# Query and key stacks copied directly within SBUF, with the key copies on ScalarE's queue, in an eight-core two-layer attention kernel

## The chip, the cores and the metric

The kernel runs on all 8 cores of one Trainium2 chip. The batch of 64 sequences is split over the cores, eight each, and the cores don't talk to one another. The metric is the time of one execution on the device, in microseconds, of the slowest core.

## The reference

Two transformer layers are computed on `x` of 64 x 128 x 256, with a context of the same shape:

```python
x = x + attention0(layernorm(x), ctx, mask)      # 16 heads of 16, biases, boolean mask
x = x + ffn0(layernorm(x))                       # weights rounded to -1, 0, 1; 256 -> 1024 -> 256
x = x + attention1(layernorm(x), ctx, lengths)   # keys beyond a length are masked
x = x + ffn1(layernorm(x))                       # base + the adapter, of 8, whose autoencoder
                                                 # reconstructs the sequence with the least loss
# attention: scores = q k^T / 4 for each head, softmax over the keys, times v, times w_o
```

## The kernel before

**Tiling.** A core takes its eight sequences as four pairs (`p` = 0 to 3) of 128 tokens each, so a tile has 256 tokens (`T`). Layers are `l` = 0 and 1. All four pairs go through layer 0's attention and feed-forward part, then layer 1's, and neighbouring pairs and layers overlap.

**Attention of one pair.** `keys` and `queries` are matmuls into one PSUM bank each. To keep precision with fp16 matmuls, each result is written as two fp16 halves into `packed[l][j]` (`j` = 1 for keys, 0 for queries): `high` on ScalarE (ACT) writes the rounded value and `low` on VectorE (DVE) the remainder. In `packed` a partition is a pair (dimension of the head, head of eight). For the scores, the 16 dimensions of a head have to lie in partitions of their own, with the heads side by side in the row. These are the stacks `qs` and `ks`: 64 rows (twice high and low of the 16 dimensions, arranged differently for keys and queries) of 8 KB each, a row 64 for the mask or the length, and two more rows for the maxima. There are three buffers of each (`NR`), used in turn by the eight uses (layer, pair).

`scores l p j` (eight steps for a pair) writes 512 scores a row into one of two banks, and `maximum` on DVE takes the row maxima. `max_high`, `max_low` and `turn_max` pack them, and `maxima`, four small DMAs of SyncE (SP), puts them into `qs`. `scores_t` then computes the transposed scores with the maxima subtracted, `exps` on ACT exponentiates them, `mix` multiplies by the values into bank V, `turn_out`, `invert`, `scale_out` and `turn_back` normalise, `output` multiplies by `w_o`, and `add_att` adds the result to `x`.

**Stacks through DRAM.** SP's `spill l j p` waits for both halves and writes `packed` (256 KB) to a DRAM scratch `scr`. `stack l j p` waits for the landing of the spill and reads it back: two DMAs of 256 KB for a key stack, one of 512 KB for a query stack. The key stack's step also sends row 64, from a DRAM row of zeros (`const_dram`) or of lengths (`len_dram`). `scores l p 0` waits for all of them.

**Order.** There is no dynamic scheduling. Five tables (`SP_ORDER`, `POOL_ORDER`, `ACT_ORDER`, `DVE_ORDER`, `PE_ORDER`) list each engine's steps, and each step waits on semaphores of its own. An engine that waits holds up everything behind it. Other steps named below: `quantise 0` to `7` (DVE) round the weights of the first feed-forward part (0 to 3 for `w1`, 4 to 7 for `w2`), after `sum_weights` on ACT and a sum on GpSimd (POOL) have found their scale; `bias_q` (DVE) adds the bias to the queries in PSUM; `values0` (DVE) copies the values; `turn` transposes the normalised `x`, and `copy_xT` (ACT) copies it from PSUM.

## Time and profile before

| | before |
|---|---|
| median of 3 runs | 242.36 us (241.62 to 243.12) |
| the profiled execution, its own time | 241.99 us |
| its span on the slowest core (core 7) | 240.2 us |
| spans of the eight cores | 235.8 to 240.2 us |
| TensorE (PE) busy | 214.5 us, 89% |
| PE weight loads | 170.1 us, 71% |
| DVE busy | 178.8 us, 74% |
| ACT busy | 152.9 us, 64% |
| POOL busy | 71.9 us, 30% |
| DMA queue of SP | 23.95 MB, 37.9% of the 16 DMA engines' time |

The span runs from a core's first instruction to its last. The time of the execution is 1.8 us longer than the span of the slowest core. Busy times leave out the issuing of DMAs.

### The profile page before, as it was taken

To read this page: it belongs to the slowest core of one execution; us is meant where nothing else is said; L and a number is where in the kernel's file an instruction comes from. 1 tells how busy PE (TensorE), PEld (TensorE's weight loads), DVE (VectorE), ACT (ScalarE), POOL (GpSimd) and SP (SyncE) were. 2 spreads that over 40 slices of the span, in tenths; PEclk is the share of its full clock that TensorE was granted. 3 is DMA by queue.
4 is the path that set the end of the run, shared out by engine and by line. 5 is a ranking of instruction groups with operands and counts; after the bars stand their busy time and mean duration, and the time that the engine had idled before them with its cause. 6 is when DMAs were issued, how large, how long until landed. Compare 5 with 4: busy or idle time off the path is not lost.

```text
span 240.2 us, 5715 instructions; the slowest of 8 cores (235.8 to 240.2 us)
## 1 busy us (share of the span) xinstructions
PE 214.5 (89%) x2100; PEld 170.1 (71%) x2100; DVE 178.8 (74%) x492; ACT 152.9 (64%) x363; POOL 71.9 (30%) x91
## 2 busy tenths in 40 slices
PE   0486757999899999999999999899999999979994
PEld 0365525677688788888889898688788777757772
DVE  6434569979979987666968487887999966966851
ACT  8846331556748366474694891765898698596930
POOL 7880100535453522053353352201101411403000
PEclk9999999999999999999999999999999999999999
DMA  4994967485844545413106205414710210212011
GB/s 114 249 281 152 232 190 167 116 280 157 220 118 112 147 108 125 91 44 91 44 4 168 57 1 136 117 47 99 165 23 3 70 43 5 66 44 54 16 46 44
DMA packets 23135, 25.50 MB, mean 106 GB/s; under 512 B 8106, under 2 KB 20900, under 8 KB 22084
## 3 DMA queue, kind: packets, MB, share of 16 engines
q1 hardware_dynamic: 22724, 23.95, 37.9%
q0 software_dynamic: 384, 1.18, 1.8%
q8 instruction: 17, 0.28, 0.5%
q14 instruction: 10, 0.08, 0.1%
HBM read 19.75 MB, written 5.25 MB: 104 GB/s over the span
## 4 chain that ended last, share of the span: by engine, by line
PE 76%; DMA 8%; SPq 5%; DVE 4%; ACT 4%; issue 2%; DVEq 0%; ACTq 0%
PE psum L1308 6%; PE psum L1320 6%; PE psum L1244 6%; PE psum L1343 6%; PE psum L1294 6%; PE psum L1370 5%; PE psum L1356 5%; PE psum L1232 5%; PE psum L1334 5%; PE psum L1278 5%; DMA ctxT<-in_ctx 5%; PE psum L1255 5%; PE psum L1261 4%; DMA qs<-scr 3%; PE psum L1214 3%; PE psum L1397 3%
## 5 line engine op out<-in xcount | busy, mean ns | idle before, releaser
L791 ACT ACTIVATE pT<-psum 128x512 f32<-128x512 f32 x64 | 36.2, 595 | 27.5 <-PE psum L1294 27.4
L1004 DVE TENSOR_REDUCE mx<-psum 128x4 f32<-128x512 f32 x64 | 42.2, 680 | 7.5 <-PE psum L1278 7.2
L854 ACT ACTIVATE dif<-dif 128x256 f32<-128x256 f32 x64 | 25.8, 408 | 5.1 <-DVE dif L1108 5.0
L1108 DVE SCALAR_TENSOR_TENSOR dif<-psum,small,xT 128x256 f32<-128x256 f32 x64 | 26.5, 476 | 3.4 <-PE psum L1370 3.4
L697 POOL TENSOR_TENSOR hhl<-work,hhl 128x512 f16<-128x512 f32 x16 | 18.6, 1162 | 25.2 <-ACT hhl L823 25.1
L1278 PE MATMUL psum<-ks,qs 65*128 65x128 f16 x256 | 24.2, 219 | 0.0
L1294 PE MATMUL psum<-qs,ks 67*128 67x128 f16 x256 | 23.5, 219 | 0.0
L665 POOL TENSOR_TENSOR rstd<-veps,mhalf 128x2 f32<-128x2 f32 x16 | 11.3, 708 | 40.5 <-DVE veps L921 40.4
L1294 PEld LDWEIGHTS psum<-qs,ks 67*128 67x128 f16 x256 | 18.4, 98 | 6.6 <-ACT pT L791 0.8
L1278 PEld LDWEIGHTS psum<-ks,qs 65*128 65x128 f16 x256 | 18.4, 97 | 6.6 <-issue 1.0
L719 ACT ACTIVATE xn<-xr,shift,rstd 128x256 f32<-128x256 f32 x32 | 17.6, 595 | 5.5 <-DVE shift L936 5.4
L1244 PE MATMUL psum<-xT,wq 128*128 128x256 f32 x64 | 17.3, 418 | 2.5 <-DVE packed L984 1.8
L1232 PE MATMUL psum<-ctxT,wk 128*128 128x256 f32 x64 | 17.3, 418 | 1.7 <-DMA ctxT<-in_ctx 1.7
L1308 PE MATMUL psum<-pT,v 128*32 128x128 f32 x512 | 17.3, 276 | 1.1 <-ACT pT L791 1.1
L1255 PE MATMUL psum<-wv,ctxT 128*128 128x256 f32 x64 | 15.6, 387 | 1.7 <-DMA bvb<-in_bv 0.8
L1035 DVE STREAM_TRANSPOSE otok<-psum 128x256 f32<-128x256 f32 x32 | 12.3, 424 | 5.8 <-PE psum L1308 5.8
L1320 PE MATMUL psum<-wo,attT 128*128 128x256 f32 x64 | 15.7, 388 | 1.0 <-issue 0.7
L1356 PE MATMUL psum<-xT,wd1s 128*128 128x256 f32 x64 | 15.8, 389 | 0.7 <-ACT xT L766 0.7
L1334 PE MATMUL psum<-xs,w1q 128*128 128x256 f16 x128 | 16.3, 273 | 0.0
L1244 PEld LDWEIGHTS psum<-xT,wq 128*128 128x128 f32 x64 | 12.6, 208 | 4.9 <-DVE packed L984 2.1
L1261 PE MATMUL psum<-hide,veil 128*128 128x512 bf16 x32 | 12.2, 383 | 4.2 <-DMA qs<-scr 2.2
L1308 PEld LDWEIGHTS psum<-pT,v 128*32 128x32 f32 x512 | 13.0, 109 | 4.1 <-ACT pT L791 1.6
(125 smaller groups left out, 450.9 us busy)
## 6 DMA issues: line engine op xcount, KB each, us to landing
scr<-packed SPq DMA_DIRECT2D x16, 256.0 KB, 2.3
ks<-scr SPq DMA_DIRECT2D x16, 256.0 KB, 4.2
qs<-scr SPq DMA_DIRECT2D x8, 512.0 KB, 5.0
xr<-in_x SPq DMA_DIRECT2D x4, 256.0 KB, 3.1
ctxT<-in_ctx SPq DMA_DIRECT2D x4, 256.0 KB, 5.8
dif<-in_w1t SPq DMA_DIRECT2D x1, 1024.0 KB, 8.5
hhl<-in_w2t SPq DMA_DIRECT2D x1, 1024.0 KB, 11.1
qs<-mrows SPq DMA_DIRECT2D x64, 2.0 KB
```

What stands on the lines that cost most here:

```text
L791: nc.scalar.activation(pT[:, j], XB[j % 2][:], ACT.Exp, scale=SCALE).then_inc(exp_done[l].sem, 1)
L1004: nc.vector.reduce_max(mx[:, l, b, 2 * s + half::4], SB[j % 2][:].rearrange("p (a t) -> p a t", a=4), AX.X).then_inc(max_done[l].sem, 1)
L1108: ins = nc.vector.scalar_tensor_tensor(out=dif[:, e % 4, k], in0=bank[f"rec{e}"][:, k * T:k * T + T], scalar=bd2s[:, e, k:k + 1], in1=xT3[ ...
L1232: ins = nc.tensor.matmul(dst[:, m * T:m * T + T], wk[l][:, k, m * P:m * P + P], ctxT[:, p, k * T:k * T + T], start=(k == 0), stop=(k == KD ...
L1244: ins = nc.tensor.matmul(dst[:, m * T:m * T + T], wq[l][:, k, m * P:m * P + P], src[:, k], start=(k == 0), stop=(k == KD - 1))
L1255: ins = nc.tensor.matmul(dst[:, b * D:b * D + D], ctxT[:, p, k * T + b * P:k * T + b * P + P], wv[l][:, k], start=(k == 0), stop=(k == KD ...
L1278: ins = nc.tensor.matmul(S[:, a * P:a * P + P], qs[0:MASK_ROW + 1, r, h, t0:t0 + P], ks[0:MASK_ROW + 1, r, h, t0:t0 + P], start=(l == 1), ...
L1294: ins = nc.tensor.matmul(X[:, a * P:a * P + P], ks[0:ROWS, r, h, t0:t0 + P], qs[0:ROWS, r, h, t0:t0 + P], start=(l == 1), stop=(l == 1 or ...
L1308: ins = nc.tensor.matmul(V[32 * a:32 * a + 32, n * P:n * P + P], v2[l][:, b, n // 2 * UH + 2 * a + n % 2], pT[:, 4 * b + n, a * P:a * P + ...
L1320: ins = nc.tensor.matmul(dst[:, b * D:b * D + D], attT[:, l, b, k], wo[l][:, k], start=(k == 0), stop=(k == KD - 1))
L1334: ins = nc.tensor.matmul(dst[:, m * T:m * T + T], w1q[:, k, f0:f0 + P], xs16[:, part, k], start=(n == 0), stop=(n == 2 * KD - 1))
L1356: ins = nc.tensor.matmul(dst[:, m * T:m * T + T], wd1s[:, k, e0:e0 + 2].rearrange("p e r -> p (e r)"), xT3[:, p % 2, k], start=(k == 0), s ...
```

## The change

- The scratch `scr` and the step `spill` are gone. A stack is copied from `packed` in SBUF into `qs` or `ks` in SBUF.
- A copy moves one half to 16 rows: 16 x 8 pieces of 1 KB, 128 KB. Each half stands in the stack twice, so a step has two copies and a stack four.
- The query copies (`stack l p part`) are SP's. The key copies (`key_stack l p part`) are issued by ACT on its own queue. Part 0 waits for the high half alone, part 1 for the low half.
- Row 64 of `ks` is a step of its own on SP, `key_row l p`, with a semaphore of its own (`row_landed`). `stacked` now counts the copies of one side (queries or keys) of a layer.
- `high l j p` waits until the four copies of the pair before have landed, where it waited for the spill of the pair before.
- All five order tables are new.

```diff
-            def spill(l, j, p):
-                ((k_high if j else q_high)[l]).done(sp, p)
-                ((k_low if j else q_low)[l]).done(sp, p)
-                sp.dma_start(scr[l][j][p].rearrange("part d (h n) -> (d h) part n", h=UH),
-                             packed[l][j][:].rearrange("p part m t -> p part (m t)")).then_inc(scr_written[l][j], 16)
-            def stack(l, j, p):
-                dst = (ks if j else qs)[:, ring(l, p)]
-                rows_of = dst.rearrange("r h t -> r (h t)")
...
-                sp.wait_ge(scr_written[l][j], 16 * (p + 1))
-                if not j:
-                    sp.dma_start(rows_of[0:MASK_ROW], scr[l][0][p].rearrange("part d n -> (part d) n").unsqueeze(1)
-                                 .to_broadcast([2 * HD, 2, H * T])).then_inc(stacked[l][p], 16)
-                    return
-                for c in range(2):
-                    sp.dma_start(rows_of[2 * HD * c:2 * HD * c + 2 * HD], scr[l][1][p].rearrange("part d n -> d part n"))\
-                        .then_inc(stacked[l][p], 16)
+            def stack(l, p, part):
+                dst = qs[:, ring(l, p)]
+                if before(l, p, NR):
+                    last, pair = before(l, p, NR)
+                    st_ready[last].done(sp, pair)
+                ((q_low if part else q_high)[l]).done(sp, p)
+                for n in range(2):
+                    r0 = (2 * part + n) * HD
+                    sp.dma_start(dst[r0:r0 + HD].rearrange("d (h m) t -> d h (m t)", m=KD),
+                                 packed[l][0][:, part].rearrange("p m t -> p (m t)")).then_inc(stacked[l][0], 16)
...
+            def key_stack(l, p, part):
+                dst = ks[:, ring(l, p)]
+                if before(l, p, NR):
+                    last, pair = before(l, p, NR)
+                    st_ready[last].done(act, pair)
+                ((k_low if part else k_high)[l]).done(act, p)
+                for n in range(2):
+                    r0 = (2 * n + part) * HD
+                    nc.scalar.dma_start(dst[r0:r0 + HD].rearrange("d (h m) t -> d h (m t)", m=KD),
+                                        packed[l][1][:, part].rearrange("p m t -> p (m t)")).then_inc(stacked[l][1], 16)
...
             def high(l, j, p):
...
-                    act.wait_ge(scr_written[l][j], 16 * p)
+                    act.wait_ge(stacked[l][j], 64 * p)
...
             def scores(l, p, j):
...
-                    pe.wait_ge(stacked[l][p], 64 if l or p < NR else 48)
+                    for side in range(2):
+                        pe.wait_ge(stacked[l][side], 64 * (p + 1))
+                    if l or p < NR:
+                        pe.wait_ge(row_landed[l][p], 16)
```

DVE's order before, from the scale of the first weights (L892) to the first maxima (L1004): the low halves of the second pair's keys (L979) and queries (L984), the values (L994) and the rounding of `w1` (L897, L899) come first.

```order
L892 TENSOR_SCALAR gam<-gam 128x1
L895 RECIPROCAL gam<-gam 128x1
L979 SCALAR_TENSOR_TENSOR packed<-psum,small,packed 128x256 x2
L994 TENSOR_TENSOR v_0<-psum,bvb 128x16x16 x2
L984 TENSOR_TENSOR packed<-psum,packed 128x512
L897 TENSOR_SCALAR dif<-dif,gam 128x2048
L899 TENSOR_SCALAR dif<-dif 128x2048
L1004 TENSOR_REDUCE mx<-psum 128x4 x2
```

The same stretch in the changed kernel (L897 is the scale, L1009 the maxima):

```order
L897 TENSOR_SCALAR gam<-gam 128x1
L900 RECIPROCAL gam<-gam 128x1
L902 TENSOR_SCALAR dif<-dif,gam 128x2048
L999 TENSOR_TENSOR v_0<-psum,bvb 128x16x16 x2
L904 TENSOR_SCALAR dif<-dif 128x2048
L984 SCALAR_TENSOR_TENSOR packed<-psum,small,packed 128x256 x2
L972 SCALAR_TENSOR_TENSOR psum<-anyb,small,psum 128x256 x2
L1009 TENSOR_REDUCE mx<-psum 128x4 x2
```

The second pair's `bias_q` (L972) has moved in ahead of the first maxima, and its `low` of the queries out, behind them.

PE's order from the first layer's second queries (L1244) to the first scores (L1261 and L1278), before, and then in the changed kernel (L1249, L1266 and L1286):

```order
L1244 MATMUL psum<-xT,wq 128x256 x4
L1232 MATMUL psum<-ctxT,wk 128x256 x4
L1255 MATMUL psum<-wv,ctxT 128x256 x8
L1261 MATMUL psum<-hide,veil 128x512
L1278 MATMUL psum<-ks,qs 128x128 x4
```

```order
L1237 MATMUL psum<-ctxT,wk 128x256 x4
L1219 MATMUL psum<-ident,xn 128x128 x4
L1260 MATMUL psum<-wv,ctxT 128x256 x4
L1249 MATMUL psum<-xT,wq 128x256 x4
L1266 MATMUL psum<-hide,veil 128x512
L1286 MATMUL psum<-ks,qs 128x128 x4
```

The second pair's `queries` now stand directly ahead of the first scores, and the second half of the `values` has moved behind the sixth.

ACT's order in the changed kernel, from the first `copy_xT` (L771) to the second pair's keys. The DMA rows (L717) are `key_stack`; before, no DMA stands in this queue:

```order
L771 ACTIVATE xT<-psum 128x512
L717 DMA ks<-packed 16x8x512 x4
L724 ACTIVATE xn<-xr,shift,rstd 128x256
L787 ACTIVATE packed<-psum 128x512
L724 ACTIVATE xn<-xr,shift,rstd 128x256
L731 ACTIVATE w1q,gam<-dif 128x2048
L731 ACTIVATE w2q,gam<-hhl 128x2048
L771 ACTIVATE xT<-psum 128x512
L783 ACTIVATE packed<-psum,small 128x256 x2
```

The sums of the weights (L731) now stand ahead of the second pair's `copy_xT`; before, they came right behind it.

## Rows read from the trace of the kernel before

**Rows 1.** The page: busy tenths of PE in 40 slices of 6 us

```profile
PE   0486757999899999999999999899999999979994
```

**Rows 2.** Windows of core 7: stretch, length, busy of PE, PEld, DVE, ACT, POOL, clock, DMA

```profile
0.00:50.00 50.00, 31.70 (x210) 22.36 (x211) 32.49 (x84) 27.08 (x33) 19.43 (x36) 1.00 0.72 192
50.00:205.00 155.00, 152.87 (x1671) 125.82 (x1670) 124.32 (x342) 105.04 (x250) 47.86 (x51) 1.00 0.36 92
205.00:240.20 35.20, 29.90 (x223) 21.93 (x221) 21.95 (x69) 20.78 (x81) 4.58 (x5) 1.00 0.15 46
...
33.00:50.00 17.00, 14.56 (x152) 9.71 (x153) 15.96 (x43) 6.53 (x12) 3.67 (x5) 1.00 0.62 156
...
75.00:160.00 85.00, 83.79 (x918) 70.40 (x919) 63.88 (x170) 54.32 (x111) 29.95 (x30) 1.00 0.35 88
```

**Rows 3.** PE's waits, 33 to 80 us, then 80 to 200 us: total, times, longest

```profile
PE psum L1261 <- DMA qs<-scr: 2.2, 1, 2.2
...
PE psum L1308 <- ACT pT L791: 1.1, 2, 1.0
```

**Rows 4.** Core 7's span and core 0's, and their second `add_att` in the timeline

```profile
core 0: 235.8 us, clock 0.993
...
core 7: 240.2 us, clock 1.000
...
77.10 0.69 DVE L1069 TENSOR_TENSOR xr<-psum,xr 128x512 f32<-128x512 f32 x1 [0.16 <-PE psum L1320]
...
81.11 0.69 DVE L1069 TENSOR_TENSOR xr<-psum,xr 128x512 f32<-128x512 f32 x1 [0.16 <-PE psum L1320]
```

**Rows 5.** Timeline of core 7, start of the first scores: start, us, engine, what

```profile
19.88 0.60 ACT L782 ACTIVATE packed<-psum 128x512 f16<-128x512 f32 x1 [2.96 <-DVE psum L967]
...
20.63 0.68 DVE L984 TENSOR_TENSOR packed<-psum,packed 128x512 f16<-128x512 f32 x1
20.86 1.91 ACT L726 ACTIVATE w1q<-dif 128x2048 f16<-128x2048 f32 x1
...
23.39 0.88 DVE L967 SCALAR_TENSOR_TENSOR psum<-anyb,small,psum 128x256 f32<-128x256 bf16 x2 [2.09 <-PE psum L1244]
...
24.83 0.15 DVE L892 TENSOR_SCALAR gam<-gam 128x1 f32<-128x1 f32 x1 [0.56 <-POOL gam L704]
...
25.20 0.58 SPq L552 DMA_DIRECT2D qs<-scr  x1
...
25.99 0.88 DVE L979 SCALAR_TENSOR_TENSOR packed<-psum,small,packed 128x256 f16<-128x256 f32 x2 [0.81 <-ACT packed L778]
...
27.96 0.76 DVE L994 TENSOR_TENSOR v<-psum,bvb 128x256 f32<-128x256 f32 x2 [1.10 <-PE psum L1255]
...
29.23 1.28 DVE L897 TENSOR_SCALAR dif<-dif,gam 128x2048 f32<-128x2048 f32 x1
...
30.55 1.23 DVE L899 TENSOR_SCALAR dif<-dif 128x2048 f32<-128x2048 f32 x1
...
32.95 0.39 PE L1261 MATMUL psum<-hide,veil 128*128 128x512 bf16 x1 [2.18 <-DMA qs<-scr]
...
33.60 1.29 DVE L1004 TENSOR_REDUCE mx<-psum 128x4 f32<-128x512 f32 x2 [1.83 <-PE psum L1278]
```

**Rows 6.** The same timeline: the first `mix` and the first `turn_out`

```profile
48.10 1.08 PE L1308 MATMUL psum<-pT,v 128*32 128x128 f32 x32
...
49.84 0.75 DVE L1035 STREAM_TRANSPOSE otok<-psum 128x256 f32<-128x256 f32 x2
```

**Rows 7.** SP's DMAs of the scratch: ns to issue (min/median/max), then us to landing; at last landings into ks

```profile
L539 SPq DMA_DIRECT2D scr<-packed x16: 360/368/535, 15.6 to 160.8; - x16
L556 SPq DMA_DIRECT2D ks<-scr x16: 561/589/1304, 23.3 to 153.7; - x16
...
DMA to landing us min/median/max: 2.1/4.2/7.7
...
DMA to landing us min/median/max: 3.6/4.1/5.8
```

More of the change, by code:

```diff
@@ L192 @@
[L192 removed]
+keys 0 0; turn 0 0; count 0; queries 0 0; count 1; keys 0 1; turn 0 1; values 0 0; queries 0 1; scores 0 0 0
+scores 0 0 1; scores 0 0 2; scores 0 0 3; scores 0 0 4; scores 0 0 5; values 0 1; scores 0 0 6; scores 0 0 7; keys 0 2
+scores 0 1 0; scores 0 1 1; scores_t 0 0 0; scores_t 0 0 1; scores 0 1 2; scores 0 1 3; scores_t 0 0 2; scores_t 0 0 3
+scores 0 1 4; scores 0 1 5; turn 0 2; scores_t 0 0 4; scores_t 0 0 5; scores 0 1 6; scores 0 1 7; scores_t 0 0 6
@@ new lines @@
+mix 0 0 0; queries 0 2; count 2; scores_t 0 0 7; values 1 0; mix 0 0 1; keys 0 3; keys 1 0; scores_t 0 1 0
+scores_t 0 1 1; output 0 0; scores_t 0 1 2; scores_t 0 1 3; scores 0 2 0; scores_t 0 1 4; turn 0 3; scores_t 0 1 5
+scores 0 2 1; scores_t 0 1 6; scores 0 2 2; mix 0 1 0; scores 0 2 3; count 3; scores 0 2 4; turn 1 0; scores_t 0 1 7
+queries 0 3; scores 0 2 5; ffn_up 0 0; scores 0 2 6; scores 0 2 7; ffn_up 0 1; mix 0 1 1; ffn_up 0 2; values 0 2
+scores_t 0 2 0; ffn_up 0 3; scores_t 0 2 1; output 0 1; scores 0 3 0; scores_t 0 2 2; scores_t 0 2 3; keys 1 1
@@ L875, in _ @@
             steps = {f.__name__: f for f in (
-                k_rows, ones_columns, sum_weights, round_weights, split_high, normalise, copy_xT, high, exps,
+                key_stack, k_rows, ones_columns, sum_weights, round_weights, split_high, normalise, copy_xT, high, exps,
                 values1, relus, h_highs, hd_relus, squares, a_relus, relu_each)}
```

221 lines of the change are left out of this document (106 added, 115 removed).

## Prediction

> **What bounds the kernel now.** I read the slices of the page first: PE is busy nine tenths and more nearly everywhere, except in the first 48 us and in the last 30 [rows 1]. The windows give this in microseconds [rows 2]. PE stands idle for 18.3 us before 50 us (50 less 31.70), for 2.1 us in the 155 us up to 205, and for 5.3 us after that. So what a change can give is mainly the start. In the middle, PE's queue is full, and a stack that lands sooner is worth nothing there: the waits of PE hold one wait for a stack, 2.2 us for the very first query stack, and none for a later one [rows 3].
>
> Does time saved at the start reach the end? The eight cores of this one execution answer that. Core 0 ends at 235.8 us and core 7 at 240.2, 4.4 us apart. Their second `add_att` starts at 77.10 and 81.11 us, 4.0 apart, so from there on they need 158.7 and 159.1 us [rows 4]. From the middle of layer 0 the program runs like a full pipe. A microsecond gained ahead of it is a microsecond at the end.
>
> The start is thus what to look at closely [rows 5]. The first query stack's high half is written at 20.5 us (19.88 + 0.60) and its low half at 21.3. Its DMA is issued at 25.20, after the spill and its landing, and PE begins the first scores at 32.95: 11.6 us from the low half to the scores. DVE takes the first maxima at 33.60. From there DVE is the bound, with 15.96 of 17 us busy between 33 and 50 while PE has 14.56 [rows 2]. The first `mix` starts at 48.10 and `turn_out` at 49.84 [rows 6].
>
> **The change part by part.** All times are of core 7 in the profiled execution, which took 241.99 us for a span of 240.2; that is 0.37 us under the median of the three runs.
>
> *The round trip removed.* The new copies of the first queries can be issued at about 20.9 and 21.7 us; I allow 0.4 us for the `count` that now stands ahead of `queries` on PE. Four copies and the row of zeros at 0.4 to 0.6 us each on SP [rows 7] put the last issue at 23.4 us. No row shows a copy within SBUF. The nearest are the landings of `packed` to DRAM (2.1 us at the least) and of the first query stack (7.7 at the most) [rows 7]. I take about 4, since the queue is still full of weights then. The first stack is complete at 25.5 to 31.1 us, likely near 27.4, against 32.95. The key copies are issued before 18 us and aren't last.
>
> *What is late next.* Two things stand between the stack and the maxima, and they decide how much of those 5.5 us counts. (1) On PE the second pair's `queries` are now directly ahead of the first scores. They need `copy_xT 0 1`, which now stands behind `sum_weights` on ACT. That began at 20.86 and took two passes of 1.91 us; it now follows a `normalise` and begins near 21.4, so `copy_xT` ends at about 25.9, the `queries` at 27.9, and the first scores are there at 28.5. (2) On DVE, the scale of the weights comes at 24.83 now and near 25.4 then. Ahead of the first maxima the new table has: scale and reciprocal 0.3, rounding 1.28 and 1.23, values 0.76, the second pair's low keys 0.88 and its `bias_q` 0.88 [rows 5]. The sum is 5.3 us, so `maximum 0 0 0` starts at 30.7 us, against 33.60. DVE is last. **The gain at the first maxima is 2.9 us, not 5.5**, and the stack has cover until about 30.1.
>
> *From the maxima to the first mix.* Between `maximum 0 0 0` and `turn_out 0 0 0` the new table has a `low` (0.68), a small `epsilons` (0.17) and two more maxima (2 x 0.65) that stood elsewhere, and one rounding less (1.23): 0.9 us more. DVE is full there, so `turn_out` starts 2.0 us sooner, near 47.9. `mix 0 0 0` needs only the maxima up to 0 1 5, and it moves with it by 2.0 us.
>
> *What PE has done by then.* In the new order two steps more stand ahead of `mix 0 0 0` on PE: `scores 0 1 7` and `turn 0 2`. These are about 0.45 us each, from the pace of 0.44 us a step in that stretch. The pipe behind the mix is shorter by 0.9 us. Together the start gives 2.0 + 0.9 = **2.9 us**.
>
> *ACT's issues.* There are 32 new DMA issues on ACT. On SP an issue takes 0.36 to 0.65 us [rows 7], so 0.5 each, 16 us, beside 152.9 busy. Eight lie at the start, where ACT waits anyway. Of the other 24, twenty lie between 75 and 160 us. ACT is busy 54.32 of those 85 us [rows 2] and would have about 64. What they can cost is an `exps` that PE waits for; PE waited 1.1 us in all for one between 80 and 200 us [rows 3]. If ACT is still executing while it issues, the cost is nothing; I take 0 here and keep the other end as a rival. The cover is ACT's 21 us of idle time. A gain is excluded, since an issue frees nothing on ACT.
>
> *SP and the DMA engines.* SP loses 16 spills and 24 stack DMAs and gets 32 copies, eight issues fewer in all. It isn't a bound (it waits for DVE and PE most of the time). 4 MB less are moved. The pieces are 1 KB where the stacks had 8. In the middle the DMA engines are 0.36 busy [rows 2], so I take 0. Reordering of loads (the context ahead of the mask) leaves the same bytes ahead of the first `keys`: 0.
>
> *The other reorderings.* The rest of the tables shifts steps by one or two places; the total of each engine's work is unchanged. The holes of PE in the middle (2.1 us) and the end (5.3 us) I take as they are, with 1.5 us either way.
>
> The sum: span 240.2 - 2.9 = 237.3, the execution 239.1, and against the median 242.36 - 2.9 = **239.5 us**.
>
> **The rivals.**
>
> *A, more than forecast.* Steps ahead of the maxima wait less than I think, or the new order closes holes in the middle. If the first scores at 28 us set the pace instead of DVE, the gain is 32.95 - 28 = 5.0 us, and the time is 237.4. For it: PE holds 2.1 us of holes in the middle that a new order may fill. Against it: DVE's 94% in the stretch.
>
> *B, the gain is given back or never comes: 240.9 to 242.4.* One way is a late landing. A 256 KB DMA into 32 rows of `ks` lands in 3.6 us at the least, one from 128 rows to DRAM in 2.1 [rows 7], so narrow rows seem to cost 1.5 us. Copies into 16 rows carry as much per row. If the four query copies are served one after another, they need 2.1 + 4 x 1.5 = 8.1 us from 20.9, to 29.0, and with the value weights (384 KB, some 1.8 us at the 209 GB/s that flow there) ahead of them 30.8, past the cover of 30.1. The same lateness hits the second pair, whose copies stand before the first `maxima`. That takes 1 to 3 us of the 2.9. The Trainium skill has a rule that speaks for this rival (SBUF — State Buffer, "Door 1: The DMA port swizzle"): a transfer's rate follows from how many of the 16 ports its partitions reach, and 16 partitions reach only four, 104 GB/s measured there. By that page a copy of 128 KB streams for an estimated 1.3 us, a little below my 1.5. The other way to B is new holes of PE: the new order has less slack ahead of one of the `mix` steps.
>
> *C, slower: ACT's queue.* The place is the 24 issues of `key_stack` among `exps` and `relus` from the third pair on, and above all the low-half ones, where ACT waits for DVE's `low` with `exps` queued behind it. PE's `mix` and then the banks of `scores_t` wait for those `exps`. If half of the 24 fall where PE waits, at 0.5 us, PE loses 6 us: 242.4 - 2.9 + 6 = 245.5. The point from which it decides is PE's wait for `pT`: 1.1 us now, and above 4.0 the gain is gone. For it: ACT is an engine in strict order and between 75 and 160 us already at 64%. Against it: its longest waits there are for PE. The Trainium skill (DMA: Bandwidth & Descriptors, "Issuing engines are not separate DMA queues") holds that issuing from more engines saves only the issue time of a sequencer and no transfer time. SP's issue time isn't on PE's path in any row here, so by that page moving the keys to ACT buys nothing in the middle, and what it costs is left.
>
> **How the numbers follow.** Forecast (start limited by DVE, 2.9 us, within 1.5 either way: 238.0 to 241.0) 0.47; A 0.14; B 0.25; C 0.14. A measurement of this kernel can tell about 1% from no change, 2.4 us, so the bounds are 239.9 and 244.8. A is faster. Of the forecast's own range some seven tenths lie below 239.9. Of C some eight tenths lie above 244.8. Faster 0.14 + 0.33 = 0.47; slower 0.11; the same 0.42. The range reaches from A (237.0) over B to the near half of C: 237.0 to 243.6, which leaves out 2 in 10.
>
> **What would show it.** In the profile after: the first scores of core 7 at 28 to 29 us, waiting for PE's own `queries` and not for a landing; DVE's first maxima at 30.7, with no idle time from 25.4 on; `mix 0 0 0` near 46 us; PE's idle time before 50 us down from 18.3 by about 3, that of 50 to 205 us still near 2; PE's wait for `pT` under 3. The forecast fails if the first maxima are at 30.7 and the span doesn't follow (then ACT's queue or new holes took it), if a landing is what the first scores wait for beyond 30.1, or if a copy takes ACT over 0.65 us to issue.

## The result and the profile after

The changed kernel took 254.83 us (median of 4 runs, 252.94 to 257.92), the kernel before 242.19 us beside it (4 runs, 241.62 to 243.12). The ratio is 1.050, with a 95% interval of 1.042 to 1.058: slower by 5 per cent, where 239.5 us was forecast and 243.6 was the end of the range. The profiled execution took 256.57 us for a span of 254.7 us, on core 1; the other cores' spans are 247.8 to 251.6 us. Some executions of any kernel here are slower, with a lower granted clock on some cores; the ratios leave them out, the medians don't.

The page after, core 1: busy tenths of PE in slices of 6.4 us, the granted clock and the share of the DMA engines.

```profile
PE   0671488599999969999899799989999999988995
...
PEclk9998589779999967999999999999999999999999
DMA  5899919973597830012500720775500111101111
```

Against [rows 1] there is a hole in PE at the fourth slice, where the DMA engines show a 9, and behind this hole and two later ones PEclk falls, to 5, 7 and 6. The windows of core 1 give this in microseconds, with the columns of [rows 2].

```profile
0.00:50.00 50.00, 26.00 (x122) 18.95 (x123) 24.95 (x69) 22.78 (x25) 19.57 (x36) 0.87 0.84 172
50.00:205.00 155.00, 149.58 (x1605) 121.59 (x1607) 118.00 (x322) 98.05 (x219) 46.27 (x47) 0.96 0.39 70
205.00:254.70 49.70, 44.73 (x386) 33.33 (x375) 32.29 (x103) 32.77 (x120) 6.97 (x8) 1.00 0.13 39
20.00:30.00 10.00, 1.33 (x3) 1.15 (x4) 1.23 (x4) 3.86 (x5) 0.40 (x1) 0.67 1.11 178
```

The same stretch of the kernel before, 20 to 30 us on core 7:

```profile
20.00:30.00 10.00, 6.94 (x30) 5.49 (x31) 5.42 (x13) 6.07 (x9) 0.78 (x2) 1.00 0.72 178
```

Two readings. First, the span is 14.5 us longer (254.7 against 240.2), and it divides cleanly. PE's idle time is 24.0 us before 50 us (18.3 before), 5.4 up to 205 (2.1) and 5.0 after that (5.3): 8.7 us more. PE's busy time is 220.3 us for the same work, against 214.5 in the three windows of [rows 2]: 5.8 us more, from stretches at half the clock. Second, between 20 and 30 us the DMA engines move the same 178 GB/s in both kernels, but they show a share of 1.11 instead of 0.72 (over 1, since packets of one engine overlap in the records). By these records the bytes moved in that stretch keep the engines busy for longer than before; m1 below measures the new copies alone.

What PE waits for, in total, times and longest: first from 0 to 50 us, then from 50 to 205.

```profile
PE psum L1260 <- DMA bvb<-in_bv: 8.8, 1, 8.8
PE psum L1237 <- DMA wk<-in_wk: 8.6, 1, 8.6
PE psum L1266 <- DMA qs<-packed: 3.7, 1, 3.7
...
PE psum L1266 <- issue: 2.5, 1, 2.5
...
PE psum L1316 <- ACT pT L796: 0.2, 1, 0.2
```

The wait for `wk` is the very first load, and the kernel before has its like (8.2 us there, put down to the mask). New are 8.8 us for bv, the bias of the values (0.8 before), and 3.7 us for the second query stack. The wait for `pT` [rows 3] has gone from 1.1 to 0.2. The second query stack was at its limit before the change too: its read-back was issued at 34.95 us and landed 6.1 us later, at 41.1, and PE had waited 0.60 us for it.

```profile
41.18 0.38 PE L1261 MATMUL psum<-hide,veil 128*128 128x512 bf16 x1 [0.60 <-issue]
```

The timeline of core 1 answers to [rows 5] as follows: `sum_weights`, then PE's first `values`, the scale of the weights on DVE, the first scores and maxima, the second pair's `low` of the queries, the matmul behind the wait for their stack, the first `turn_out`; at last the matmul behind the third hole.

```profile
26.14 1.91 ACT L731 ACTIVATE w1q<-dif 128x2048 f16<-128x2048 f32 x1 [7.02 <-DMA hhl<-in_w2t]
...
28.67 3.78 PE L1260 MATMUL psum<-wv,ctxT 128*128 128x256 f32 x8 [8.84 <-DMA bvb<-in_bv]
...
28.71 0.15 DVE L897 TENSOR_SCALAR gam<-gam 128x1 f32<-128x1 f32 x1 [8.70 <-POOL gam L697]
...
32.49 0.76 DVE L999 TENSOR_TENSOR v<-psum,bvb 128x256 f32<-128x256 f32 x2 [2.10 <-PE psum L1260]
...
34.66 0.38 PE L1266 MATMUL psum<-hide,veil 128*128 128x512 bf16 x1
...
35.86 1.28 DVE L1009 TENSOR_REDUCE mx<-psum 128x4 f32<-128x512 f32 x2
...
38.46 0.68 DVE L989 TENSOR_TENSOR packed<-psum,packed 128x512 f16<-128x512 f32 x1
...
47.38 0.59 PE L1266 MATMUL psum<-hide,veil 128*128 128x512 bf16 x1 [3.72 <-DMA qs<-packed]
...
58.93 0.78 DVE L1040 STREAM_TRANSPOSE otok<-psum 128x256 f32<-128x256 f32 x2
...
92.08 0.59 PE L1266 MATMUL psum<-hide,veil 128*128 128x512 bf16 x1 [2.52 <-issue]
```

`sum_weights` begins at 26.14 us instead of 20.86 because `w2t` is late; the bias bv is behind it. The eight matmuls of the first `values` take 3.78 us, where eight of their kind take 1.95 at full clock, and DVE waits 2.10 us for them. Behind both later waits the matmul by `veil` takes 0.59 us instead of 0.38.

These rows say where the 14.5 us arise. The first maxima come 2.3 us later than before (35.86 against 33.60). From there to the first `turn_out` it is 23.1 us, where it was 16.2 (33.60 to 49.84): 6.8 us more, and the largest part. From `turn_out` to the end it is 195.8 us, where it was 190.4: 5.4 us more.

The DMAs, by KB and median us from issue to landing, in the changed kernel:

```profile
ks<-packed ACTq DMA_DIRECT2D x32, 128.0 KB, 4.0
qs<-packed SPq DMA_DIRECT2D x32, 128.0 KB, 4.6
...
hhl<-in_w2t SPq DMA_DIRECT2D x1, 1024.0 KB, 16.6
...
bvb<-in_bv SPq DMA_DIRECT2D x1, 128.0 KB, 17.6
```

and the two loads in the kernel before:

```profile
hhl<-in_w2t SPq DMA_DIRECT2D x1, 1024.0 KB, 11.1
...
bvb<-in_bv SPq DMA_DIRECT2D x1, 128.0 KB, 3.1
```

(bv was asked for at 22.75 us there and at 11.07 now, behind 2 MB of ffn weights.) ScalarE's issues, in ns, minimum, median and maximum:

```profile
L717 ACTq DMA_DIRECT2D ks<-packed x32: 554/602/1389, 13.3 to 174.9; - x32
```

### The profile page after: what moved, and what is told of

Same layout as the page of the kernel before. It is cut to its first block, busy times and chain, and to the rows that moved or that the text cites. A ratio compares the mean times of both kernels' runs of the same rounds, so it can differ in the third digit from the quotient of the medians.

```text
span 254.7 us, 5729 instructions; the slowest of 8 cores (247.8 to 254.7 us)
## 1 busy us (share of the span) xinstructions
PE 220.3 (87%) x2100; PEld 173.9 (68%) x2100; DVE 175.2 (69%) x492; ACT 153.6 (60%) x363; POOL 72.8 (29%) x91
## 4 chain that ended last, share of the span: by engine, by line
PE 73%; DMA 12%; DVE 5%; issue 4%; ACT 3%; SPq 2%; POOL 1%; DVEq 0%; ACTq 0%
DMA bvb<-in_bv 7%; PE psum L1316 6%; PE psum L1302 6%; PE psum L1266 6%; PE psum L1286 6%; PE psum L1260 6%; PE psum L1342 6%; PE psum L1351 6%; PE psum L1328 5%; PE psum L1378 5%; PE psum L1249 4%; PE psum L1364 4%; PE psum L1237 4%; DMA qs<-packed 3%; PE psum L1405 2%
## 5 line engine op out<-in xcount | busy, mean ns | idle before, releaser
L1009 DVE TENSOR_REDUCE mx<-psum 128x4 f32<-128x512 f32 x64 | 42.4, 679 | 19.3 <-PE psum L1286 19.1
L658 POOL TENSOR_TENSOR rstd<-veps,mhalf 128x2 f32<-128x2 f32 x16 | 12.4, 773 | 59.2 <-DVE veps L926 59.2
L1286 PE MATMUL psum<-ks,qs 65*128 65x128 f16 x256 | 25.4, 226 | 2.5 <-issue 2.5
L1237 PE MATMUL psum<-ctxT,wk 128*128 128x256 f32 x64 | 18.9, 451 | 8.6 <-DMA wk<-in_wk 8.6
L1286 PEld LDWEIGHTS psum<-ks,qs 65*128 65x128 f16 x256 | 19.2, 101 | 9.8 <-issue 5.1
L1302 PEld LDWEIGHTS psum<-qs,ks 67*128 67x128 f16 x256 | 19.8, 103 | 8.6 <-issue 2.6
L1302 PE MATMUL psum<-qs,ks 67*128 67x128 f16 x256 | 25.5, 228 | 0.1
L1260 PE MATMUL psum<-wv,ctxT 128*128 128x256 f32 x64 | 17.2, 416 | 8.8 <-DMA bvb<-in_bv 8.8
L1237 PEld LDWEIGHTS psum<-ctxT,wk 128*128 128x128 f32 x64 | 13.8, 226 | 10.9 <-issue 8.8
L1260 PEld LDWEIGHTS psum<-wv,ctxT 128*128 128x128 f32 x64 | 12.7, 207 | 10.8 <-DMA bvb<-in_bv 9.1
L1266 PE MATMUL psum<-hide,veil 128*128 128x512 bf16 x32 | 13.4, 419 | 7.3 <-DMA qs<-packed 3.7
L1249 PE MATMUL psum<-xT,wq 128*128 128x256 f32 x64 | 16.3, 400 | 0.6 <-ACT xT L771 0.6
L1342 PE MATMUL psum<-xs,w1q 128*128 128x256 f16 x128 | 16.6, 273 | 0.0
L821 ACT ACTIVATE work<-psum,small 128x256 f32<-128x256 f32 x32 | 13.4, 475 | 3.0 <-PE psum L1342 3.0
## 6 DMA issues: line engine op xcount, KB each, us to landing
hhl<-in_w2t SPq DMA_DIRECT2D x1, 1024.0 KB, 16.6
```

The costliest lines, as they stand in the source:

```text
L1009: nc.vector.reduce_max(mx[:, l, b, 2 * s + half::4], SB[j % 2][:].rearrange("p (a t) -> p a t", a=4), AX.X).then_inc(max_done[l].sem, 1)
L1237: ins = nc.tensor.matmul(dst[:, m * T:m * T + T], wk[l][:, k, m * P:m * P + P], ctxT[:, p, k * T:k * T + T], start=(k == 0), stop=(k == KD ...
L1249: ins = nc.tensor.matmul(dst[:, m * T:m * T + T], wq[l][:, k, m * P:m * P + P], src[:, k], start=(k == 0), stop=(k == KD - 1))
L1260: ins = nc.tensor.matmul(dst[:, b * D:b * D + D], ctxT[:, p, k * T + b * P:k * T + b * P + P], wv[l][:, k], start=(k == 0), stop=(k == KD ...
L1266: nc.tensor.matmul(dst[:].rearrange("p (a t) -> p a t", a=4), veil[:], hidden_keys.unsqueeze(1).to_broadcast([P, 4, P]), start=True, stop= ...
L1286: ins = nc.tensor.matmul(S[:, a * P:a * P + P], qs[0:MASK_ROW + 1, r, h, t0:t0 + P], ks[0:MASK_ROW + 1, r, h, t0:t0 + P], start=(l == 1), ...
```

## The experiments

Each group shared a chip and its runs of the kernel before, whose median lay between 241.18 and 242.57 us. "Ratio" is always to those.

### Is it the copies or the new order?

e1_old_tables_direct, the old tables with direct copies in the place of the read-backs, and nothing spilled:

```diff
-  sp.dma_start(scr[l][j][p]..., packed[l][j]...)            # spill
+  for part in range(2):
+      for n in range(2):                                    # in stack
+          sp.dma_start(dst[r0:r0 + HD]..., packed[l][j][:, part]...)
```

> The kernel before with its own five tables, its loads and its issue on SP's queue. Only the way of a stack is changed: the spill is left out, and a stack step issues the four direct copies of 128 KB at the place where it read from DRAM (a stack step still waits for both halves). Theory S (the direct copies hold the DMA engines: 512 KB into 16 rows at a time flow at some 100 GB/s, and the weights, whose landing the start waits for, come 5 to 9 us late): slower than before by 3 to 9 us, 245 to 251 us, with the weights of the feed-forward part landing later than 20 us. Theory T (the new tables are at fault, the copies cost nothing): 240 to 243 us.

263.29 us, ratio 1.089 (1.083 to 1.095). So direct copies with the old tables lose more than the whole change does, and not by late weights: the first copies are issued from 20.16 us, and `w2t` has landed in 10.6 us before that. ScalarE's waits show a new kind:

```profile
ACT packed L776 <- DMA ks<-packed: 10.6, 1, 10.6
ACT packed L772 <- DMA ks<-packed: 9.1, 2, 4.8
...
ACT packed L776 <- DMA qs<-packed: 2.7, 1, 2.7
```

e2_new_tables_dram, the new tables with the round trip:

```diff
-  sp.dma_start(dst[r0:r0 + HD]..., packed[l][0][:, part]...)
+  sp.dma_start(scr[l][0][p]..., packed[l][0]...)            # part 0
+  sp.wait_ge(scr_written[l][0], 16 * (p + 1))               # part 1
+  sp.dma_start(dst[0:MASK_ROW]..., scr[l][0][p]...)
```

> The changed kernel with its tables of ACT, DVE, PE and POOL, but the stacks go through DRAM as before: SP spills and reads back the queries, ACT issues the spill of the keys once both halves are there, and SP reads the keys back ahead of the queries. SP's table is the new one, with the key rows moved next to the stacks. Theory S: the cause is gone with the direct copies, so 239 to 245 us, the weights landing at 20 to 22 us. Theory T: stays at 250 us or more, since the holes come from the tables. In between (245 to 250): both have a part.

279.56 us, ratio 1.160 (1.152 to 1.168). It doesn't answer its question: the new tables give a stack one slot, and a round trip needs two, so SP stands in its waits with the next loads behind it. What the new order is worth by itself stays open. One thing it does show: its loads stand as in the changed kernel, bv and wv right behind `w2t`, and `w2t` lands in 10.3 to 12.0 us over the eight cores, as before the change (10.7 to 11.6).

### What a copy costs by itself

m1_copies_alone, DMAs one group after another with nothing else running:

```diff
+  lone:  rows 0-15 of a tile <- 128 rows, 128 KB      four: four of these, rows 0-63
+  apart: two, rows 0-15 and 32-47                     then two, rows 0-15 and 16-31
+  same:  128 rows <- 128 rows, 512 KB                 quad: the same in four DMAs of 1 KB a row
+  spilled: 128 rows -> DRAM, 256 KB     deep: DRAM -> 32 rows, 256 KB     tall: DRAM -> 64 rows, 512 KB
```

> No part of the reference is computed: x is loaded and stored as the output. SP issues copies of several shapes and waits for each group, three times over: one copy as in the changed kernel (128 KB, 128 rows of 1 KB to 16 rows of 8 KB), four of them into 64 rows, two into rows 0 and 32, two into rows 0 and 16, 512 KB from 128 rows to 128 rows, the same in four parts, four copies of 16 rows of 8 KB to 16 rows, 256 KB from 128 rows to DRAM, and from DRAM 256 KB into 32 rows and 512 KB into 64 rows. Theory S says that the copy into few rows is slow by itself: four of them 5 us and more (100 GB/s) against 3.5 us or less for 512 KB to 128 rows, and rows 0 and 32 slower together than rows 0 and 16. The rival (a piece of 1 KB costs a fixed time whatever the rows) gives the four-part copy to 128 rows in 1 KB pieces the same time as the four narrow ones, and makes the 16-row copies of 8 KB pieces fast.

SP waits for each group before the next. The windows are cut at the groups' starts, to within 0.1 us: one copy, four, two `apart`, two into rows 0 to 31, `same`, `quad`, four copies of 16 rows of 8 KB into 16 rows each (`longs`), `spilled`, `deep`, `tall`. The columns are the length, busy DVE and POOL, the clock, the DMA share and GB/s.

```profile
11.50:14.60 3.10, 0.00 (x0) 0.00 (x0) 1.00 0.15 42
14.60:20.90 6.30, 0.00 (x0) 0.00 (x0) 1.00 0.54 83
20.90:25.30 4.40, 0.00 (x0) 0.00 (x0) 1.00 0.27 60
25.30:29.40 4.10, 0.00 (x0) 0.00 (x0) 1.00 0.26 64
29.40:32.40 3.00, 0.00 (x0) 0.00 (x0) 1.00 0.43 175
32.40:36.30 3.90, 0.00 (x0) 0.00 (x0) 1.00 0.39 134
36.30:41.90 5.60, 0.00 (x0) 0.00 (x0) 1.00 0.53 94
42.00:44.10 2.10, 0.00 (x0) 0.00 (x0) 1.00 0.33 125
44.10:47.40 3.30, 0.00 (x0) 0.00 (x0) 1.00 0.31 79
47.40:53.00 5.60, 0.00 (x0) 0.00 (x0) 1.00 0.40 94
```

One copy takes 3.1 us, a stack of four 6.3. The round trip of a query stack takes 2.1 + 5.6 = 7.7 us. So alone the direct way is 1.4 us faster. But 512 KB between 128 and 128 rows take 3.0 us, and 3.9 in four DMAs with the same 1 KB pieces: it is the few rows at the far end that are slow, not the size of a piece. `longs` says the same from the other side: with pieces of 8 KB, but 16 rows to a copy, four copies still take 5.6 us. By these windows a stack of four keeps all DMA engines for 3.4 us (6.3 by a share of 0.54). The round trip of a query stack keeps them for 3.0, that of a key stack, two reads into 32 rows, for about 2.5. The change saves bytes and spends engine time, if the packets' time in the records is taken as the measure.

### The held source buffer

e5_old_tables_two_key_buffers, as e1 with two `packed` buffers for the keys:

```diff
-  packed = [[sb(..., [P, 2, KD, T], F16) ...
+  packed = [[sb(..., [P, 1 + j, 2, KD, T], F16) ...
```

> The tables of before with all stacks copied directly (as e1_old_tables_direct, 263.3 us, 21 over before), but with two `packed` buffers for the keys in place of one, used in turn. In the trace of e1 ScalarE waits 19.7 us for copies ks<-packed to leave `packed` (before: none). Theory H (the copies hold the source buffer three times as long as the spill, and ScalarE's queue stands behind it): at least half of the 21 us come back, 246 to 254 us, and that wait is under 3 us. Theory O (the copies' occupation of the DMA engines and their late landing are what costs, the waits for `packed` only follow from that): 258 to 264 us, with PE waiting at the same places.

251.26 us, ratio 1.041 (1.030 to 1.052). 12 of the 21 us come back, and the waits for keys are gone; one of 7.7 us for the queries is left.

e7_keys_direct and e8_queries_direct, one side direct each, the other through DRAM. The rows of the two sides then stand in different orders, so the scores multiply rows that don't belong together; the work is the same.

```diff
-  sp.dma_start(scr[l][j][p]..., packed[l][j]...)
+  if direct(l, j, p): return          # j == 1 in e7, j == 0 in e8, and four copies in stack
```

> The tables of before; key stacks copied directly by SP, query stacks through DRAM as before. Theory H (source buffer held; in e1 19.7 us of waits for keys, 2.7 for queries): most of the 21 us of e1 are here, 254 to 263 us. Theory O (DMA occupation): a key stack costs 3.4 us of all DMA engines directly against about 2.5 through DRAM, a query stack 3.4 against 3.0, so something over half, 250 to 256 us.

> The tables of before; query stacks copied directly by SP, key stacks through DRAM as before. Theory H (held source buffer, above all of the keys): 241 to 246 us. Theory O (DMA occupation and late landing): 246 to 252 us, with PE waiting for qs<-packed. If the two halves e7 and e8 add up to far less than the 21 us of e1, the cost is in both being in flight together.

Keys alone: 260.58 us, ratio 1.080 (1.067 to 1.093). Queries alone: 246.24 us, 1.020 (1.009 to 1.031). The keys carry nearly all, and e7 has the same waits:

```profile
ACT packed L808 <- DMA ks<-packed: 17.3, 3, 7.2
...
ACT packed L812 <- DMA ks<-packed: 9.5, 1, 9.5
```

e12_layer1_direct, `direct` where l == 1:

> The tables of before; all stacks of layer 1 (issued between about 75 and 160 us) copied directly, those of layer 0 through DRAM. If the cost lies at the start, where the loads compete with the copies for the DMA engines, this is within 1 per cent of before (240 to 244 us). If it lies in each stack wherever it is (held buffer or late landing): a quarter to a half of e1's 21 us, 247 to 253 us.

248.81 us, ratio 1.031 (1.015 to 1.047), in the middle where no stack of the kernel before is waited for. The profile has one wait of 8.6 us for `ks<-packed`.

This shows what the scratch in DRAM did besides moving bytes: it was a buffer. A spill (2.3 us to landing at the median) empties `packed` at its own, earlier place in SP's table, and the read-back can wait. In e1 a copy stands where the read-back stood, and `packed` is held until SP's table comes to it, then through four issues (2.5 us) and the landing. The fourth pair's keys show it: both halves are written at 70.8 us and their buffer of `ks` has been free since 57.5, but SP waits in a step ahead of them until the same pair's queries are written, at 84.1.

```profile
84.24 3.25 SPq L548 DMA_DIRECT2D ks<-packed  x4
```

The longest of e1's waits, 10.6 us, is for the next four key copies, issued only from 92.84 us. The buffer of `ks` set the time of one stack in e1 (freed at 115.81 us, copies from 115.84), and ScalarE had no wait for that one. `high` stands in ScalarE's strict order with `exps` behind it. So with the old tables the cost is that of direct copies in these places; direct copies at the places of the spills weren't run.

e6_after_two_key_buffers, the changed kernel with the same edit:

> The changed kernel with two `packed` buffers for the keys, used in turn. With the old tables this gave back 12 of 21 us (263.3 to 251.3). In the changed kernel ScalarE's waits for a copy to leave `packed` are 3.5 us in all. Theory H (the held buffer is what costs, here too): 246 to 251 us. Theory S (with its own tables the changed kernel pays at the start, by copies and loads sharing the DMA engines, and then by late query stacks): 252 to 256 us, no more than 3.5 us under 254.8.

256.83 us (253.20 to 281.96; no interval could be formed), and no gain is seen. That cause shows in the old tables only. In the new ones, with the high half's copies issued early, ScalarE's waits for `packed` were 3.5 us. What loses the 5 per cent there is something else.

### The start: copies against loads

a3_first_key_copies_held, the changed kernel with the first key copies issued behind `sum_weights`:

```diff
-  copy_xT 0 0; key_stack 0 0 0; key_stack 0 0 1; ... sum_weights; copy_xT 0 1;
+  copy_xT 0 0; ... sum_weights; copy_xT 0 1; key_stack 0 0 0; key_stack 0 0 1;
```

> The changed kernel; only the first pair's four key copies are issued later by ScalarE, after `sum_weights` (which needs both ffn weights) and `copy_xT 0 1`, so that they don't compete with the loads. Theory S (the copies delay the loads: w2t lands 16.6 us after its issue against 11.1 before, and PE waits 8.8 us for bv): w2t lands in 12 to 15 us, the wait for bv falls to under 6 us and DVE takes the weights' sum at 25 to 27 us instead of 28.7; the first scores come at 33 to 36 us, since the keys now land late, and the time is 252 to 257. Theory L (w2t is late for another reason, such as the order of the loads): its landing stays at 16 to 17 us.

`w2t` lands in 13.3 us instead of 16.6, DVE has the scale at 26.17 instead of 28.71, and the wait for bv falls:

```profile
PE psum L1260 <- DMA bvb<-in_bv: 6.3, 1, 6.3
```

This is core 1 in both, and one core misleads here: the same load differs by up to 5 us between the cores of one execution. Over the eight cores `w2t` lands in 10.7 to 11.6 us before the change (median 11.1), in 12.5 to 17.6 after it (14.8), and in 10.5 to 13.3 here (11.4). With e2, where it isn't late either, this shows that the four early key copies make up nearly all of the delay, not the new order of the loads.

The bias has more to it. It lands at 25.82 us here, as before the change (25.89), and PE still waits 6.3 us for it, since the new order brings PE to the first `values` near 19.5 us.

The time is 255.03 us, ratio 1.052 (1.042 to 1.062): the stack itself is late now, and the first maxima come at 36.37. So this exchange wins nothing; what an early `w2t` would be worth with the stack on time too, it can't say.

x3_extra_copies_start_act, the kernel before and eight extra copies of this form on ScalarE's queue:

```diff
+  for k in range(4):     # behind the first copy_xT, and behind sum_weights
+      nc.scalar.dma_start(ks[r0:r0 + HD, k // 2]..., spare[:]).then_inc(extra, 16)
```

> The kernel before, whole, and eight extra copies of the changed kernel's form (128 KB, 128 rows to 16, from a spare buffer of zeros to rows that nobody reads) on ScalarE's own queue: four behind the first `copy_xT` (near 15 us, where the changed kernel issues its first key copies) and four behind `sum_weights` (near 27 us). Theory S (copies and loads share the DMA engines, and this delays the loads on which the start hangs): w2t lands 13 us or more after its issue (before: 11.1) and the time is 244 to 250. If traffic alone is harmless: w2t at 11 to 12 and 242 to 243.5; ScalarE's eight issues (5 us) lie beside waits.

246.63 us, ratio 1.025 (1.018 to 1.032). `w2t` lands in 13.0 us against 11.1 (11.6 to 13.1 over the eight cores, median 12.2), PE waits 3.1 us for a context load and 2.6 for the first query stack, and the first maxima come at 37.15 instead of 33.60 [rows 5]. Part of it isn't traffic. ScalarE does nothing while it issues:

```profile
14.34 3.51 ACTq L734 DMA_DIRECT2D ks<-spare  x4
17.89 1.09 ACT L723 ACTIVATE xn<-xr,shift,rstd 128x256 f32<-128x256 f32 x2 [2.97 <-issue]
```

The kernel before begins that `xn` at 15.83 us.

x1_extra_copies_everywhere and x2_extra_copies_at_start had put the extra copies on SP's queue, 64 behind all stacks or 16 behind the first four, and SP waited for one group before it issued the next:

> The kernel before, whole and with its own round trips, and beside them 64 extra copies of the changed kernel's form (128 KB, 128 rows to 16 rows, from a spare buffer of zeros to rows that nobody reads): four after each of the 16 read-backs, issued by SP, which waits for the last four before it issues more. So the traffic of all direct copies is added and nothing of the round trips is taken away. Theory O (occupation of the DMA engines is what the direct copies cost): at 3.4 us of all engines for four, 54 us more of them, and the time goes to 252 us or more, with PE waiting for stacks and loads. Theory H (dependency: buffers held until the copy has landed): the traffic alone costs under 5 us, 242 to 247.

> As x1, with the extra copies only behind the four read-backs of the first two pairs (16 copies, issued up to about 35 us). If the start is where the traffic hurts, most of what x1 loses is here: over half. If it is harmless here, within 1 per cent of before.

285.76 us (1.172, 1.162 to 1.182) and 259.13 us (1.069, 1.059 to 1.079). I read little from the sizes: SP's four issues (2.5 us) and its wait stood ahead of each next read-back, so traffic and queue aren't apart.

### The clock behind the holes

f1_after_clock_kept and f2_after_clock_kept_18, the changed kernel with matmuls of no use in front of the first `values`:

```diff
+  if (l, p) == (0, 0):
+      for _ in range(32):        # 18 in f2
+          nc.tensor.matmul(dst[:, 0:D], ident[:], wk[0][:, 0], start=True, stop=True)
```

> The changed kernel, with 32 additional matmuls (ident by wk, about 0.25 us each, into the bank that the first `values` overwrite) on PE in front of the first `values`, where PE stood idle for 8.8 us waiting for bv; the matmuls compute nothing that is used. Theory K (the half clock after the idle stretch is part of the loss: first `values` 3.78 us where 1.95 is usual, `queries` behind them slower too): first scores 1.5 to 2.5 us sooner than 34.66, PE's granted clock in 0 to 50 us up from 0.87 to about 0.95, and the time 251 to 254 us. If DVE, which stands at the same 28.7 us, sets the pace: first maxima still near 35.9 and the time as before, 254 to 256.

> As f1_after_clock_kept, with 18 additional matmuls in place of 32: at the 0.44 us each that f1 shows they take 7.9 us, inside the 8.8 us that PE waits for bv anyway. Theory K (half clock behind the idle stretch costs): first `values` in 1.9 us instead of 3.78, first scores near 32.5, first maxima near 34 (35.86 in the changed kernel) and 2 to 4 us less than 254.8. If it isn't part of the loss: 254 to 256.

f1 missed its aim: the 32 took 13.98 us, beyond the hole, and the time was 260.94 us (1.076). In f2 the 18 fit:

```profile
19.12 7.94 PE L1258 MATMUL psum<-wk,ident 128*128 128x256 f32 x36
28.62 1.99 PE L1263 MATMUL psum<-wv,ctxT 128*128 128x256 f32 x8 [1.56 <-DMA bvb<-in_bv]
30.45 1.89 PE L1249 MATMUL psum<-xT,wq 128*128 128x256 f32 x8
32.18 0.38 PE L1269 MATMUL psum<-hide,veil 128*128 128x512 bf16 x1
```

With bv no earlier (28.62 against 28.67) the first scores are at 32.18 instead of 34.66, and the first maxima at 34.03 instead of 35.86. The time is 252.78 us, ratio 1.045 (1.038 to 1.053). The trace shows the 1.8 us at the maxima; in the time the two intervals overlap, so a gain isn't measured. And f2 bounds what the start can explain: its first maxima are 0.4 us later than in the kernel before (34.03 against 33.60), and it is still 4.5 per cent slower. The first `turn_out` comes at 57.16, 23.1 us behind the maxima as in the changed kernel.

### ScalarE's queue

x4_extra_copies_middle_act, the kernel before and 40 extra copies on ScalarE's queue:

```diff
+  if l == 1 or (j == 1 and p > 1):     # in high: the four copies of x3, once the last four have landed
```

> The kernel before, whole, and 40 extra copies on ScalarE's queue from the third pair of layer 0 on: four behind each of ten `high` steps. If traffic of this form is what costs in the middle, by late landings of stacks: 247 us or more and PE waits for qs<-scr or mrows after 60 us. If it is harmless there, because stacks have slack: 242 to 244, and then the 40 issues on ScalarE (24 us of its queue, rival C of the prediction) are harmless as well.

266.06 us, ratio 1.101 (1.090 to 1.112). 40 issues at 0.605 us (the median) are 24 us, about the loss of 25; but ScalarE also waited at two places, over 13 us, for the last four to land, which the changed kernel hardly does. So the price of an issue on a busy ScalarE is bounded at 0.6 us and not measured by itself.

### Direct where the latency is exposed, and a better order

e10_first_pair_direct, `direct` for the first pair alone:

> The tables of before; only the stacks of the very first pair are copied directly (by SP, in the place of their read-back), the other 14 go through DRAM. This is the one place where PE waits for a stack in the kernel before (2.2 us). If the direct copy is worth something where its latency is exposed: 239 to 241 us. If landing under load takes what the round trip took: 241 to 243. If the copies' occupation delays the loads: 243 to 246.

246.11 us, ratio 1.014 (1.006 to 1.022). Even there it loses: SP's eight issues run to 27.97 us, the next spills wait behind them, and the first maxima come at 36.90.

e9_first_read_back_sooner, through DRAM, with SP's table changed:

```diff
-  spill 0 1 0; spill 0 0 0; store_zeros; weights 2; stack 0 1 0; stack 0 0 0;
+  spill 0 1 0; store_zeros; stack 0 1 0; weights 2; spill 0 0 0; stack 0 0 0;
```

> The kernel before, all stacks through DRAM; only SP's table is changed at the start: the first key stack is read back, and the value weights are asked for, while SP would wait for the first query stack, so that the query spill has its read-back directly behind it. The query read-back is issued about 1 us sooner (24.2 instead of 25.2 us) with less in flight. DVE is the bound there, so 240.5 to 242.5 us is expected, and the same as before is the likeliest.

247.15 us, ratio 1.011 (1.003 to 1.018), slightly slower. The edit did the opposite of what it was for: the query spill now stands behind the key read-back (22.31 us) and the value weights and goes out at 25.41, so the query read-back is issued at 29.09 us instead of 25.20 [rows 5]. No version here beats the kernel before.

## Why the prediction was wrong

**The steps that failed.** The forecast had the first maxima at 30.7 us, `turn_out` at 47.9 and the end at 237.3. They came at 35.86, 58.93 and 254.7 on the slowest core. So of the 17.4 us that were missed, 5.2 lie ahead of the maxima, 5.9 between them and `turn_out`, and 6.4 behind it. The first failed by a cost put at nothing, the other two by a path that was never added up, that of the later query stacks.

**Ahead of the maxima: DMA costed at nothing.** "4 MB less are moved ... In the middle the DMA engines are 0.36 busy, so I take 0", and for the loads "the same bytes ahead of the first `keys`: 0". I counted bytes, and looked at the middle. In the changed kernel the first key stack's copies are in flight with 2 MB of ffn weights, share 0.72 rose to 1.11 at an unchanged 178 GB/s, and `w2t` landed in 16.6 us instead of 11.1; a3 and e2, over eight cores, show the four early copies to be nearly all of it. The list of what is late next was right in kind (DVE last, and "5.3 us" from the scale of the weights to the maxima) and had one wrong input: the scale "near 25.4". It came at 28.71, 3.3 us late. From there to the maxima it was 7.15 us, 1.85 more, and that is the half clock: `values` took 3.78 us instead of 1.95 and DVE waited for them. 3.3 + 1.85 is the whole distance from the forecast 30.7 to the measured 35.86. f2 takes the second part away, and the maxima come 1.8 us sooner.

**From the maxima to the first mix: the second query stack.** "0.9 us more" was the sum of DVE's steps; 6.8 were measured. The prediction read "none for a later one" of PE's waits for stacks, but the second stack had no slack: PE had waited 0.60 us for it. The new table puts its `low` behind four of the first maxima, at 38.46 us. The last two of its copies wait for that, not for the high half. They are issued at 39.17 and 39.76 us and take 7.4 and 7.5 us to land, where one alone takes 3.1 (m1):

```profile
DMA to landing us min/median/max: 7.4/7.5/7.5
```

That is 47.3 us, and PE, idle for 3.7 us, goes on at 47.38. The work behind the hole is at half clock until about 54 us. The landing of "about 4" is thus mis-sized where it counts: it is right at the median of all copies (4.6 and 4.0), but the first query stack's took 8.0 to 10.0 us and the second's 5.2 to 7.5. The first was complete at 30.6 us, in the stated 25.5 to 31.1 but not near 27.4, and PE did not wait for it.

**The middle** was taken as it is, "with 1.5 us either way". Its idle time rose from 2.1 to 5.4 us. 2.5 of this are one hole at 89.56 us, to which the trace gives no releaser by name. The landings give it: the last copy of the fourth query stack is issued at 86.28 us and lands 5.7 us later, at 92.0, and PE loads the first weights of that pair's scores at 92.05.

```profile
DMA to landing us min/median/max: 5.7/5.7/5.7
```

Before, that stack landed at 82.5 us for scores at 85.33. It is late by the new order above all: PE is done with the fourth `queries` at 79.2, and DVE takes their `bias_q` at 82.62, behind maxima of the pair before; in the old order it followed at once. The prediction had named this way to rival B, "the new order has less slack", and priced no stack for it. That another order of DVE would close both holes isn't shown; no run tried it.

**The half clock.** PE's additional idle time is 8.7 us of the 14.5; the other 5.8, additional busy time for the same work, I put down to the half clock behind the three long holes. But a hole of this size doesn't always bring it. Behind the third hole core 1 had 0.50 for 6 us, while core 0, whose hole there was 2.1 us long, kept full clock:

```profile
92.00:98.00 6.00, 5.92 (x23) 4.34 (x24) 0.76 (x2) 2.17 (x4) 2.65 (x3) 0.50 0.02 4
...
88.90:95.00 6.10, 6.06 (x55) 4.80 (x56) 2.54 (x5) 3.68 (x8) 3.00 (x3) 1.00 0.03 6
```

"From the middle of layer 0 the program runs like a full pipe" held for the kernel before. In the changed one core 1 needs 165.1 us from its second `add_att` (89.59 us) to the end, where 159.1 were read.

**The rivals.** B named the right places, narrow rows and copies late under load, the second pair, and new holes, at 0.25 and with a ceiling of 242.4 us. It let the lateness only take back the gain; that the copies make others late was missing, and so was the price of the second stack. Its 1.5 us for a copy is near m1's 6.3 / 4 = 1.6. C did not happen as told: it should decide at a `pT` wait above 4.0 us, and this is 0.2. Its mechanism, an issue that costs ScalarE time, exists (x3, and x4 with the reservation above), but the changed tables hold it off PE's path. For C "I take 0" was right as to PE's waits for `pT`; what ScalarE's 19 us of issues (32 at 0.6) cost at the start isn't separated. Ratio e1 against the changed kernel, 1.089 to 1.050, says that order, early halves and ScalarE's queue together win back almost half of what direct copies lose.

**Of the Trainium skill.** The rule cited for B (SBUF — State Buffer, "Door 1: The DMA port swizzle") pointed the right way: m1's 16-row copies are slow and the 128-row ones are not. The page's 104 GB/s is not reached: four copies flow at 83 GB/s in m1, and one takes 3.1 us in all, where the estimate for its stream was 1.3. The mapping's finer part isn't seen either: by that mapping rows 0 to 15 and 32 to 47 share their ports and rows 0 to 15 and 16 to 31 don't, and the two pairs took 4.33 and 4.17 us from start to start. The rule cited for C (DMA: Bandwidth & Descriptors, "Issuing engines are not separate DMA queues") says too that DMAs of all issuing engines interleave on the same 16. The trace agrees, with `w2t` on SP's queue delayed by copies on ScalarE's, and I had used only its half on issue time.

**Still open**: what the new order is worth without the copies (e2 doesn't tell), how the 7.5 us of the second stack's last copies divide between their form and the loads beside them, and whether direct copies win anything once the second and fourth query stacks are written earlier. The part of the loss behind the first maxima is read from the traces of the two kernels; no run takes it away.

## What to carry to other kernels

Count DMA work in engine time by the shape of the far side, not in bytes: in m1 four 128 KB copies into 16 rows each cost somewhat more engine time (3.4 us) than a query stack's round trip through DRAM (3.0). Before taking out a scratch, ask what it decoupled; here it freed its source in 2.3 us at the median, and a direct copy left in the read-back's place holds the buffer, and the engine that fills it, until that place is reached and the copy has landed. When tables are reordered, follow every stack from its last half to its first reader and not the first one alone. Read a load's landing on all cores before dividing it up. And price a long hole in PE twice, once for the idle time and once for the work that may stand behind it at half clock: 8.7 us of idle time came with 14.5 us of loss on this core.

## What the runs showed of the hardware

- Copies within SBUF from 128 rows of 1 KB into 16 rows: 3.1 us for 128 KB, 6.3 us for four; into 128 rows 512 KB take 3.0 us.
- The share of the DMA engines can rise from 0.72 to 1.11 at the same 178 GB/s.
- A DMA issue on ScalarE takes 0.60 us at the median (0.55 to 1.39), and the activations behind it wait: in x3 four of them held the next one for 2.97 us.
- After holes of 8.8, 3.7 and 2.5 us core 1's PE had a granted clock of 1.2 GHz for the work behind; core 0 kept 2.4 GHz behind one of 2.1 us at the same place as the last. f2, with the first hole filled, had 2.4 GHz there.
- A 1 MB load took 10.7 to 11.6 us to land over the eight cores, and 12.5 to 17.6 with four copies into 16 rows beside it.
